# A third tap of a depthwise convolution moved from VectorE to TensorE

**Trace summary.** One profiled execution on the slowest core, in us unless ns is written; L12 is line 12 of the kernel. 1 busy time (PEld: TensorE's weight loads), 2 busy tenths in 40 slices (PEclk: granted clock), 3 DMA queues, 4 the chain that ended last, 5 costly groups with the idle time before them and its releaser, 6 DMA issues. The chain is left out here.

```text
span 5047.0 us, 96713 instructions
## 1 busy us (share of the span) xinstructions
PE 4180.2 (83%) x33202; PEld 3416.3 (68%) x33202; DVE 2782.1 (55%) x5709; ACT 2171.4 (43%) x3576; POOL 1306.8 (26%) x1237
## 2 busy tenths in 40 slices
PE   7898898986388888899877759999999999997323
PEld 5666666664256666666666649999999999996222
DVE  1799999998423333333366665555555555553222
ACT  1355555554212121121122236666666666665222
POOL 0255555555401111111155530000000000001565
PEclk7999999998666667766755559999999999998555
DMA  3455555552377777877544443434444444433777
GB/s 103 130 165 166 163 167 169 173 159 96 91 174 188 192 190 187 195 184 192 140 139 140 140 147 131 156 135 151 137 149 144 142 149 137 155 131 118 256 242 248
DMA packets 529746, 803.76 MB, mean 159 GB/s; under 512 B 51803, under 2 KB 381373, under 8 KB 524341
## 3 DMA queue, kind: packets, MB, share of 16 engines
q1 hardware_dynamic: 421764, 497.21, 33.6%
q0 software_dynamic: 54000, 171.49, 10.3%
q10 hardware_dynamic: 53696, 131.29, 9.0%
HBM read 502.35 MB, written 297.47 MB: 158 GB/s over the span
## 5 line engine op out<-in xcount | busy, mean ns | idle before, releaser
L1537 DVE TENSOR_TENSOR h_split<-HM,h_split 128x512 fp32r<-128x512 f32 x568 | 386.7, 691 | 482.7 <-ACT h_split L1502 482.7
L1440 PE MATMUL psY<-w_split,h_split 128*128 128x256 f32 x2272 | 633.8, 279 | 0.0
L1441 PE MATMUL psY<-w_split,h_split 128*128 128x256 f32 x2272 | 627.8, 276 | 0.0
L1442 PE MATMUL psY<-w_split,h_split 128*128 128x256 f32 x2272 | 627.5, 276 | 0.0
L1520 ACT ACTIVATE HM<-psH,b_sb 128x512 f32<-128x512 f32 x568 | 390.6, 688 | 534.8 <-PE psH L1442 534.8
L435 DVE SCALAR_TENSOR_TENSOR psF<-XL,dw_sb,psF 128x512 f32<-128x512 f32 x768 | 547.1, 747 | 14.7 <-PE psF L397 13.5
L773 PE MATMUL psA<-KT,SEL 96*128 96x96 bf16 (+2 forms) x3072 | 484.4, 325 | 10.4 <-DVE SEL L730 10.3
L665 DVE COPY A<-psA 120x384 f32<-120x384 f32 (+2 forms) x384 | 197.0, 513 | 495.0 <-PE psA L773 494.6
L1427 POOL DMA_DIRECT2D ye<-Y x71 | 54.1, 762 | 1565.7 <-DVE Y L1564 1520.9
L1440 PE MATMUL psH<-x_split,w_split 128*128 128x512 f32 x1136 | 442.4, 389 | 8.2 <-DVE w_split L1537 8.2
L1442 PE MATMUL psH<-x_split,w_split 128*128 128x512 f32 x1136 | 448.5, 395 | 0.0
(11 more groups left out here) (177 smaller groups left out, 8086.8 us busy)
## 6 DMA issues: line engine op xcount, KB each, us to landing
w_sb<-in_w SPq DMA_DIRECT2D x142, 1024.0 KB, 8.2
V<-v_pad SPq DMA_DIRECT2D x880, 96.0 KB
taps_t<-KB SPq DMA_DIRECT2D x64, 768.0 KB, 3.7
KT<-taps_t ACTq DMA_DIRECT2D x144, 288.0 KB, 7.6
xe<-zero ACTq DMA_DIRECT2D x40, 1024.0 KB
p_XR<-xe SPq DMA_DIRECT2D x71, 512.0 KB, 4.7
ye<-Y POOLq DMA_DIRECT2D x71, 512.0 KB, 4.4
X<-in_x SPq DMA_DIRECT2D x64, 512.0 KB, 5.1
```

What stands on the lines that cost most here:

```text
L1440: nc.tensor.matmul(out, a[0], b[0], start=start, stop=False)
L1441: nc.tensor.matmul(out, a[0], b[1], start=False, stop=False)
L1442: return nc.tensor.matmul(out, a[1], b[0], start=False, stop=stop)
L1537: return nc.vector.tensor_tensor(part, whole, high, ALU.subtract)
```

**Old kernel.**

- median of three runs: 5051.45 us (5048.54 to 5057.24)
- span of the profiled execution: 5047.0 us
- TensorE busy in the span: 4180.2 us (83%)
- VectorE busy: 2782.1 us (55%)
- ScalarE busy: 2171.4 us (43%)
- GpSimd busy: 1306.8 us (26%)
- 750 to 1000 us, in the feature stage: TensorE, VectorE, ScalarE, GpSimd busy: 225.00, 238.90, 131.21, 130.62 us
- granted clock of TensorE there: 0.97
- the convolution's VectorE instructions that write psF: 768, 747 ns each, 547.1 us
- the diagonal products: 713 ns each, 287.1 us

**Computes.**

```python
xh = jnp.transpose(x, (0, 2, 3, 1)).reshape(n, L, c)
v = (xh @ vp_w.T + vp_b).reshape(n, h, w, c)
om_in = jnp.transpose(x.reshape(n, h, w, c), (0, 3, 1, 2))
dw = jax.lax.conv_general_dilated(om_in, dw_w, (1, 1), ((1, 1), (1, 1)), feature_group_count=c, ...)
dw = dw + dw_b[None, :, None, None]
omf = jnp.transpose(dw, (0, 2, 3, 1)).reshape(n, L, c)
om = (omf @ om_w.T + om_b).reshape(n, h, w, -1)[..., :G * P * 3]
...
out = _dcn_core(v, offset, mask)
...
x = x + _L0_conv_ref(_ln_c(x), ...)
t = t + _L0_ffn_ref(_ln_t(t), ...)
```

**Modification.** The taps done as diagonal products on TensorE are three and not two. VectorE does six taps of each half and not seven, so 12 instructions per chunk and not 14 (`DWN`); TensorE does six diagonal products per chunk and not four. All positions in VectorE's program that are counted from `DWN` move with it.

```diff
-    PE_TAPS = (0, 1)
+    PE_TAPS = (0, 1, 2)
     DVE_TAPS = tuple(t for t in range(9) if t not in PE_TAPS)
     DWN = KC * len(DVE_TAPS)
```

**Outcome.** The kernel now needs 0.71% more time.

The changed kernel takes 5091.48 us (median of 6 runs, 5074.89 to 5096.58) against 5050.74 us for the kernel before in 6 runs (5041.42 to 5064.61): the medians lie 40.7 us apart. The ratio is 1.0071, with a 95% interval of 1.0052 to 1.009, which makes some 36 us. The profiled execution has a span of 5094.7 us, 47.7 us more than the one before.

The account below looks back on a forecast made before the run. The prediction took a loop through GpSimd's products, plus VectorE's additions, to bound the feature stage's step; 53 steps times 0.40 us (21 us), plus a few us at image ends, less a few in first steps, gave 5073 us, between 5048 and 5090.

Parts of the forecast that it names:

- a loop over VectorE, ScalarE and GpSimd: Feature stage, KS to the first addition into K: set by GpSimd, so it stays at 11.13 us with less VectorE work.
- the fourth value copy adds 0.40 us to the other part: Feature stage, first addition to next KS: the copy moves behind the addition, so 7.13 us becomes 7.53 us.
- this comes some 53 times: Feature stage: about 53 steps each grow by 0.40 us, 21 us in all.
- The 56 steps said to run all parts at once: Feature stage: 56 steps run all parts of the pipeline at once, with VectorE 96% busy.
- TensorE has room for the added products: Feature stage step: 1.85 us more diagonal work fits narrowly in 2.31 us of idle time, except at an image's last chunk.
- the ends of images cost a few us: Feature stage, last chunk of an image: products wait for ScalarE and value copies come late, adding a few us.
- the first convolution steps: Start of the feature stage: steps that have no additions yet take a few us off the sum.
- the rival case: Feature stage: GpSimd's products finish earlier, TensorE sets a 17.80 us step, 26 us saved, 5026 us; faster given 0.13.
- nothing changes outside the feature stage: Rest of the kernel: the sum held only feature stage terms and none for any other stage.

**Why the prediction was right about the direction and the feature stage, and wrong about the rest of the time.**

The forecast was 5073 us, 22 us more; measured were 5091.48 us, about 36 us more by the ratio 1.0071 and 47.7 us more in the profiled executions. Two causes of nearly equal size make the outcome: 25.4 us in the feature stage, whose step the prediction had right, and 26.1 us in the deformable sampling stage behind it, of which the prediction said nothing. The range reached up to 5090 us without a term for that stage, so it is luck that the measured time lies at its edge and not far above it.

In the feature stage the cause is a slid instruction. A step here is the time from one subtraction KS on VectorE to the next, and the additions are those of GpSimd's products into K. With fewer convolution instructions the places of the additions moved forward in VectorE's program and those of the value copies did not, so the fourth value copy came to stand behind the first addition. The step went from 18.29 to 18.67 us (medians of 50 steps), which makes 19 us; the first product behind the stage started at 1391.2 us and not at 1365.8 us. With two taps and only the copies moved behind the addition the step was 18.68 us; with three taps and the copies moved back it was 18.29 us.

In the deformable sampling stage the cause, shown for 16.2 of the 26.1 us, is where its code lies. The third tap lengthens TensorE's program by an estimated 384 instructions, and the stage took 1113.2 us and not 1087.1 us. With two taps and about as many idle instructions in their place it took 1110.0 us, with TensorE's waits ahead of the same products as with the change. These waits grew from 33.0 to 49.2 us, 16.2 us more. TensorE's busy time (8.1 us more) and its waits for VectorE (4.6 us more), less 2.8 us of waits for loads of V, make the rest; why those changed is not shown.

Point by point:

- That a loop over VectorE, ScalarE and GpSimd sets the part of the step from KS to the first addition, so that taking work from VectorE there brings nothing: right. That part was 11.13 us and stayed 11.14 us, VectorE 238.90 us busy of 250 before and 217.96 us after. Placing GpSimd's products ahead of its subtraction cut it to 9.35 us.
- That the fourth value copy adds 0.40 us to the other part: right, 7.13 became 7.53 us.
- That this comes some 53 times: nearly right, it is 51 times. The 56 steps said to run all parts at once are 50.
- That TensorE has room for the added products: right for most steps. They took 1.72 us more (forecast 1.85 us) and left 0.98 us idle.
- That the ends of images cost a few us: not settled. Five such steps took 19.79 to 19.99 us with the change, and 18.25 to 19.69 us before; beyond the 0.38 us of every step that is 3.4 us. In the two runs with waits added behind the stage, which have the same feature stages, the five took 96.93 us together with three taps and 95.96 us with two. That is 1.0 us more, less than the 1.9 us that the longer step alone would add.
- That the first convolution steps, which have no additions, give back a few us: wrong. The first KS came at 232.34 us and not at 229.77 us, 2.6 us later, and over all seven traces at 232.34 to 235.38 us with three taps and at 224.21 to 229.77 us with two. There VectorE waits for TensorE: from 100 to 235 us its wait for the diagonal products rose from 11.6 to 19.5 us and that for the values from 23.4 to 26.0 us.
- That the rival case, GpSimd's products ending earlier once VectorE idles, would save 26 us: it did not come. The 192 products took 1968 ns on average before and 1967 ns after. The Trainium skill, SBUF — State Buffer, section Who interferes with whom, says that a VectorE instruction with at most one SBUF input, outside its two-port modes, doesn't contend with GpSimd; the convolution instructions that were removed read one tensor from SBUF and one from PSUM, and the trace agrees.
- That nothing changes outside the feature stage: wrong, and this is the step that failed by most. It stood unsaid in the sum, which added only steps of the feature stage. The deformable stage gave 26.1 us in the profiled executions, the rest -3.8 us.

What stays open is how the second cause makes the stage's whole length: with 128 instructions more than the change, the waits returned to the products ahead of which they stand in the kernel before and fell to 35.6 us, and the stage still took 1101.9 us, mainly as TensorE waited 9.2 us longer for loads of V.

**What to carry to other kernels.**

An engine that is 96% busy, as VectorE was here, need not set the step: look for the short wait that closes a loop over other engines, split the step at it, and ask on which side of it each instruction that is removed or moved stands. Where an instruction's place in an interleaved program is counted from a length that a change alters, write down the order before and after; one slid copy of 0.40 us in each of some 51 steps was worth about 19 us here. A change that alters the number of instructions moves all code behind it, so compare the untouched stages of the two traces too before the whole difference is put down to the edit.

**What the runs showed of the hardware.**

With GpSimd's products placed ahead of its subtraction, a VectorE addition with both inputs in SBUF took 2.04 us and not 0.48 us when it met that subtraction, which reads SBUF, and ended 0.33 us after it (652.04 and 651.71 us). This shows as a longer instruction, with no idle time and no releaser. The Trainium skill, SBUF — State Buffer, section Who interferes with whom, says that a VectorE instruction with two SBUF inputs contends with a GpSimd instruction that reads SBUF, and that the shared ports are "an exclusive lock"; the trace agrees with these numbers.

TensorE's waits without a shown cause inside an image of the deformable sampling stage stand ahead of fixed products, up to 5.85 us, and moved when an estimated 384 instructions were added ahead of the stage; they grew from 33.0 to 47.0 us, and the stage took 1110.0 us and not 1087.1 us. The DMA queue of the kind "instruction" moved 130 packets in the stage and not 125, 16.4 KB each (2.05 MB in 125). The Trainium skill, Runtime: NRT & Kernel Launch, section Instruction fetch mechanics, says that instructions arrive in blocks of 16 KiB, 256 instructions, and that the cost of a block's boundary is mostly hidden. The size of the packets agrees, and so does that an estimated 512 added instructions bring the waits back to the same products; that the cost is hidden is not what this stage shows, if these waits are for instructions, which the trace does not name.

A semaphore wait that has long been met is not free on TensorE: 766 of them behind the feature stage lengthened its idle time from the last transposes to the next product from 12.3 to 42.1 us. If they fill most of it, that is an estimated 0.05 us for each wait. With 254 of them behind the kernel with three taps it was 14.3 us, where it was 12.4 us.
